# One transformer block on eight cores: embedding by matrix products, scores computed twice instead of turned probabilities, and bf16 transposes, with new static orders

### What is the reference?

```python
def cond(x, emb, W_emb, b_emb, g_norm, W_qkv, g_q, g_k, W_out):
    scale, shift = split(emb @ W_emb + b_emb, 2)
    xn = rms_norm(x, g_norm) * (1.0 + scale) + shift
    q, k, v = heads(xn @ W_qkv)
    q, k = rms_norm(q, g_q), rms_norm(k, g_k)
    attn = softmax(einsum('bhqd,bhkd->bhqk', q, k) * d ** (-0.5))
    o = einsum('bhqk,bhkd->bhqd', attn, v)
    return o + o @ W_out

def bitlinear(x, w):      # int8-like rows of x, ternary w scaled by 1 / mean|w|
    return einsum('bsd,hd->bsh', act_quant(x), weight_quant(w))

def ffn(x, w1, w2, w3):
    return bitlinear(silu(bitlinear(x, w1)) * bitlinear(x, w3), w2)

out = x + ffn(cond(x, cond_2048, ...), w1, w2, w3)
```

### What does the change do?

The embedding becomes matrix products of the conditioning vector (`emb`, `sum_e`). Scores are computed once with queries on partitions, only for the row maxima (`smax`, `max`), the negated maxima are transposed (`turn_m`, `keep_m`), and computed a second time with keys on partitions (`st`), with the maximum added by a further small product (`pick`). The exponential then writes the turned probabilities at once, 128x512 per instruction, so `turn_p` and `keep_p` are gone; the denominators come from products with ones (`den`; for the first half of the heads of a sum made by `pre`) and two VectorE transposes (`turn_d`). Activations are rounded to int16, cast to bf16 (`bf_y`, `bf_h`) and transposed as bf16. QKV weights arrive in eight pieces; six of the eight subtractions `w_lo` and six of the eight casts `w_hi` stand on GpSimd (two of six and none before); ten of the twelve `round` steps stand on GpSimd (six before). All orders and banks are new, the last tile of h is cut in four parts, and the output is stored in four pieces.

```diff
+SUMMED = (0,)
...
+PARTS = [(0, 0, 512), (0, 512, 512), (0, 1024, 384), (1, 0, 512), (1, 512, 512), (1, 1024, 256), (1, 1280, 128)]
...
 ORDER_TEXT = {
     "sp": """
-        load_x 0 / load_pack 0 / load_emb 0 / load_emb 2 / load_qkv 0 / load_qkv 1 / load_emb 1 / load_qkv 2
-        load_emb 3 / load_ffn 1 / load_qkv 3 / load_ffn 0 / load_qkv 5 / load_ffn 3 / load_qkv 4 / load_ffn 2
-        load_ffn 5 / load_ffn 7 / load_ffn 6 / load_out 0 / load_ffn 4 / load_ffn 9 / load_ffn 11 / load_ffn 8
-        load_ffn 10 / store 0 / store 1
+        load_x 0 / load_x 1 / load_emb 0 / load_emb 1 / load_qkv 0 / load_emb 2 / load_emb 3 / load_qkv 1 / load_qkv 2
+        load_qkv 3 / load_qkv 4 / load_qkv 5 / load_ffn 2 / load_ffn 1 / load_qkv 7 / load_ffn 3 / load_qkv 6
+        load_ffn 5 / load_out 0 / load_ffn 4 / load_ffn 6 / load_ffn 7 / load_ffn 0 / load_ffn 8 / load_ffn 11
+        load_ffn 9 / load_ffn 10 / store 1 / store 0 / store 3 / store 2
     """,
     "pool": """
-        x_lo 2 / x_lo 1 / w_lo 5 / w_lo 4 / round 2 / round 3 / round 1 / eye 0 / wout_hi 1 / eye 2 / wout_hi 0
-        wout_lo 0 / wout_lo 1 / eye 3 / wout_lo 3 / o_lo 0 / o_lo 1 / o_lo 2 / o_lo 3 / round 8 / round 11 / round 9
+        w_hi 0 / w_lo 0 / x_lo 0 / w_hi 1 / w_hi 2 / w_lo 2 / w_lo 3 / w_hi 5 / w_lo 5 / w_hi 7 / w_lo 7 / w_hi 6
+        w_lo 6 / eye 1 / eye 0 / eye 3 / wo_hi 0 / eye 2 / wo_lo 0 / wo_hi 2 / wo_hi 3 / wo_lo 1 / wo_lo 2 / pre 1
+        pre 3 / pre 0 / round 3 / round 0 / round 7 / round 2 / round 4 / o_lo 0 / round 5 / o_lo 1 / round 6 / round 8
+        round 10 / round 9
     """,
...
+        emb 0 / sum_e 0 / emb 1 / turn_x 2 / turn_x 0 / turn_x 1 / sum_e 1 / turn_x 3 / emb 2 / qb 1 / qb 0 / sum_e 2
+        emb 3 / qa 0 / qa 1 / sum_e 3 / qa 3 / qb 2 / qb 3 / qa 2 / qa 5 / qb 4 / qa 4 / qb 5 / qa 7 / qb 7 / qb 6
+        qa 6 / qa 8 / qa 11 / qb 8 / qa 15 / qa 13 / qb 10 / qb 9 / qa 14 / qb 11 / qa 9 / qb 14 / qb 13 / qb 15 / qa 10
+        qb 12 / qa 12 / turn_qk 0 / turn_qk 1 / qa 21 / qa 23 / qa 22 / smax 1 / qa 20 / qb 20 / qb 21 / qb 23
+        turn_qk 3 / qa 17 / qa 19 / smax 0 / turn_qk 2 / qb 18 / qb 19 / qa 16 / qb 22 / smax 2 / qb 17 / turn_m 0
+        qa 18 / qb 16 / smax 3 / st 1 / turn_m 1 / st 0 / st 2 / total 1 / pv 1 / total 0 / pv 0 / st 3 / den 0 / den 2
+        pv 2 / den 3 / pv 3 / ph 0 / ph 1 / pl 1 / pl 0 / ph 3 / ph 2 / pl 3 / pl 2 / ph 4 / pl 6 / pl 7 / ph 7 / ph 6
+        ph 5 / total 2 / turn_y 0 / pl 5 / pl 4 / gate_up 0 / gate_up 5 / gate_up 4 / gate_up 1 / turn_y 1 / gate_up 2
+        gate_up 3 / gate_up 6 / gate_up 8 / gate_up 7 / gate_up 9 / gate_up 10 / gate_up 12 / turn_h 2 / gate_up 11
+        gate_up 13 / turn_h 0 / out 2 / turn_h 1 / out 0 / out 1 / turn_h 6 / turn_h 5 / turn_h 3 / turn_h 4 / out 6
...
+                if name == "w_hi":
+                    pool.wait_ge(wqkv_loaded[k], 16)
+                    pool.tensor_scalar(unit(w_qkv_hi, k), unit(w_qkv_raw, k), 1.0, 0.0, ALU.mult, ALU.add)\
+                        .then_inc(READY[name]["pool"], 1)
+                elif name == "w_lo":
...
+                elif name == "pre":
+                    half, r = divmod(k, QUADS)
+                    for tk in range(TT):
+                        pool.wait_ge(*filled("qkv", 4 + tk))
+                        pool.wait_ge(*drained("st", QUADS * (2 * half + tk) + r))
+                    pool.tensor_tensor(probs_sum[:, r, :], probs_t[:, 2 * QUADS * half + r, :],
+                                       probs_t[:, 2 * QUADS * half + QUADS + r, :], ALU.add).then_inc(READY[name]["pool"], 1)
...
+                elif name == "keep_e":
+                    act.wait_ge(*filled("emb", k))
+                    act.copy(emb_part[:, k, :], bank[BANK["emb", k]][:, 0:2 * P]).then_inc(empty[BANK["emb", k]], 2)
...
                 elif name == "exp":
-
-                    t, _, _, col = group_of(k)
-                    use = ("scores", k)
-                    act.wait_ge(max_taken, count("dve", "max", k))
-                    if k >= SLOTS:
-                        act.wait_ge(*filled("turn_p", k - SLOTS))
-                    act.activation(probs[:, k % SLOTS, 0, :], bank[BANK[use]][:, 0:TOKENS], ACT.Exp,
-                                   bias=neg_max[:, t, col:col + 1], accum_out=den[:, t, col:col + 1])
-                    act.activation(probs[:, k % SLOTS, 1, :], bank[BANK[use]][:, TOKENS:2 * TOKENS], ACT.Exp,
-                                   bias=neg_max[:, t, col + 1:col + 2], accum_out=den[:, t, col + 1:col + 2])\
-                       .then_inc(empty[BANK[use]], 1)
-                elif name == "keep_p":
-                    act.wait_ge(*filled("turn_p", k))
...
+                    act.wait_ge(*filled("st", k))
+                    act.activation(probs_t[:, k, :], bank[BANK["st", k]][:, :], ACT.Exp)\
+                       .then_inc(empty[BANK["st", k]], 2)
...
+                elif name == "bf_y":
+                    act.wait_ge(*drained("proj", k))
+                    act.copy(y_b[:, k, :], y_i[:, k, :]).then_inc(READY[name]["act"], 1)
...
+                elif name == "emb":
+
+                    if count("pe", name, k) == 1:
+                        pe.wait_ge(pack_loaded, 16)
+                    pe.wait_ge(emb_loaded[k], 16)
+                    wait_free(name, k)
+                    for c in range(KC):
+                        ins = pe.matmul(bank[BANK[name, k]][HD * c:HD * c + HD, 0:2 * P], cond_cols[:, c, :],
+                                        emb_sb[:, k, c, :], start=True, stop=True)
+                    ins.then_inc(full[BANK[name, k]], 1)
+                elif name == "sum_e":
+
+                    if count("pe", name, k) == 1:
+                        pe.wait_ge(pick_made, 1)
+                    pe.wait_ge(*drained("emb", k))
+                    wait_free(name, k)
+                    for j in range(2):
+                        ins = pe.matmul(bank[BANK[name, k]][:, j:j + 1], emb_part[:, k, j * P:(j + 1) * P],
+                                        pick_col[:, 0:1], start=True, stop=True)
+                    ins.then_inc(full[BANK[name, k]], 1)
...
+                elif name == "smax":
+
+                    half, t = divmod(k, 2)
...
-                elif name == "turn_p":
-
-                    pe.wait_ge(*drained("scores", k))
+                elif name == "turn_m":
+                    for t in range(TT):
+                        for r in range(QUADS):
+                            pe.wait_ge(*drained("smax", QUADS * (2 * k + t) + r))
                     wait_free(name, k)
-                    for tk in range(TT):
-                        for j in range(2):
-                            at_ = (2 * tk + j) * P
-                            ins = pe.transpose(bank[BANK[name, k]][:, at_:at_ + P],
-                                               probs[:, k % SLOTS, j, tk * P:(tk + 1) * P], ident[:, :])
+                    for t in range(TT):
+                        ins = pe.transpose(bank[BANK[name, k]][:, t * P:(t + 1) * P], top[:, k, t, :], ident[:, :])
                     ins.then_inc(full[BANK[name, k]], 1)
-                elif name == "turn_d":
-
-                    t, half = divmod(k, 2)
-                    pe.wait_ge(den_inverted, count("dve", "invert", k))
-                    wait_free(name, k)
+                elif name == "st":
+
+                    half, tk = divmod(k, 2)
+                    for r in range(QUADS):
+                        wait_free(name, QUADS * k + r)
+                    for is_k in range(2):
+                        pe.wait_ge(*drained("turn_qk", 2 * half + is_k))
                     for c in range(2):
                         for r in range(QUADS):
-                            col = HALF * half + 2 * r + c
-                            ins = pe.matmul(bank[BANK[name, k]][HD * r:HD * r + HD, c * P:(c + 1) * P],
-                                            den_inv[:, t, col:col + 1].to_broadcast([P, HD]), ident[:, :],
-                                            start=True, stop=True)
-                    ins.then_inc(full[BANK[name, k]], 1)
-                elif name == "pv":
-
-                    for t in range(TT):
-                        pe.wait_ge(*drained("qkv", 4 + t))
-                    for r in range(QUADS):
-                        pe.wait_ge(*drained("turn_p", QUADS * k + r))
-                    wait_free(name, k)
+                            rows = slice(HD * r, HD * r + HD)
+                            use = (name, QUADS * k + r)
+                            pe.matmul(bank[BANK[use]][:, c * TOKENS:(c + 1) * TOKENS],
+                                      qk_t[rows, half, 1, c, tk * P:(tk + 1) * P], qk_t[rows, half, 0, c, :],
+                                      start=True, stop=False)
+                        if c == 0:
+                            pe.wait_ge(pick_made, 2)
+                            pe.wait_ge(*drained("turn_m", half))
+                        for r in range(QUADS):
```

(112 more changed lines are left out.)

703 lines of the change are left out of this document (352 added, 351 removed).

### What does the profiler show before the change?

One profiled execution on the slowest core, in us unless ns is written; L12 is line 12 of the kernel. 1 busy time (PEld: TensorE's weight loads), 2 busy tenths in 40 slices (PEclk: granted clock), 3 DMA queues, 4 the chain that ended last, 5 costly groups with the idle time before them and its releaser, 6 DMA issues.

```text
span 101.5 us, 1705 instructions; the slowest of 8 cores (93.9 to 101.5 us)
## 1 busy us (share of the span) xinstructions
PE 73.4 (72%) x546; PEld 51.8 (51%) x546; DVE 72.0 (71%) x162; ACT 68.8 (68%) x145; POOL 27.6 (27%) x28
## 2 busy tenths in 40 slices
PE   0006105999992599995768559999999997979870
PEld 0006004778880488773636447777766543544520
DVE  1043585999569403979994996796899789989820
ACT  5040209436479688799999898799899969993300
POOL 2000000706044531992954020300203293000000
PEclk9999999999987556999999985999999999999999
DMA  2989899999999999931999000000000000000202
GB/s 64 277 119 168 187 350 402 407 334 308 316 322 315 322 306 341 384 147 30 325 381 380 32 6 0 0 0 6 0 0 6 0 0 0 0 6 0 101 9 103
DMA packets 4025, 16.38 MB, mean 161 GB/s; under 512 B 432, under 2 KB 432, under 8 KB 3888
## 3 DMA queue, kind: packets, MB, share of 16 engines
q1 hardware_dynamic: 4016, 16.26, 50.2%
HBM read 15.74 MB, written 0.52 MB: 160 GB/s over the span
## 4 chain that ended last, share of the span: by engine, by line
PE 41%; DMA 28%; SPq 13%; ACT 5%; issue 5%; DVE 4%; DVEq 0%; ACTq 0%
DMA w_qkv_raw<-in_w_qkv 19%; DMA w_raw<-in_w 9%; PE bank L622 8%; PE bank L707 6%; PE bank L754 5%; PE bank L735 5%; SPq L352 5%; SPq L350 5%; PE bank L660 4%; PE bank L687 4%; SPq L361 3%; PE bank L634 2%; PE bank L671 2%; PE bank L648 2%; DVE neg_max L872 2%
## 5 line engine op out<-in xcount | busy, mean ns | idle before, releaser
L510 ACT ACTIVATE junk<-w_raw 128x1408 int8<-128x1408 f32 (+2 forms) x11 | 15.1, 1369 | 3.5 <-DMA w_raw<-in_w 3.4
L660 PE MATMUL bank<-ident,probs 128*128 128x128 f32 x64 | 9.7, 288 | 2.8 <-DVE o_f L900 2.2
L406 POOL TENSOR_SCALAR w_int<-w_raw,w_scale 128x1408 int16<-128x1408 f32 (+2 forms) x6 | 9.2, 1539 | 6.9 <-DVE w_scale L926 6.9
L735 PE MATMUL bank<-w_raw,y_t 128*128 128x512 bf16 (+1 forms) x48 | 10.4, 362 | 0.8 <-ACT y_t L530 0.8
L872 DVE TENSOR_REDUCE neg_max<-bank 128x2 f32<-128x512 f32 x16 | 10.4, 681 | 0.3 <-PE bank L648 0.3
L660 PEld LDWEIGHTS bank<-ident,probs 128*128 128x128 f32 x64 | 7.4, 147 | 5.3 <-ACT probs L485 3.7
L483 ACT ACTIVATE probs<-bank,neg_max 128x256 f32<-128x256 f32 x16 | 7.8, 484 | 1.6 <-DVE neg_max L872 1.6
L590 PE MATMUL bank<-w_qkv_hi,x_hi 128*128 128x512 f32 x12 | 4.6, 520 | 5.8 <-ACT w_qkv_hi L439 5.8
L380 POOL TENSOR_TENSOR x_lo<-scratch,x_hi 128x256 fp32r<-128x256 f32 x2 | 3.4, 1716 | 19.5 <-DVE x_hi L812 19.5
L398 POOL TENSOR_TENSOR x_lo<-o_f,x_hi 128x256 fp32r<-128x256 f32 x4 | 3.3, 821 | 19.2 <-DVE x_hi L904 16.4
L570 PE MATMUL bank<-ident,qk 128*128 128x128 f32 x8 | 1.9, 424 | 8.6 <-DVE qk L808 8.6
(11 more groups left out here) (125 smaller groups left out, 191.1 us busy)
## 6 DMA issues: line engine op xcount, KB each, us to landing
w_raw<-in_w SPq DMA_DIRECT2D x8, 704.0 KB, 22.0
w_qkv_raw<-in_w_qkv SPq DMA_DIRECT2D x6, 512.0 KB, 13.5
w_raw<-in_w SPq DMA_DIRECT2D x3, 768.0 KB, 9.0
emb_sb<-in_w_emb SPq DMA_DIRECT2D x4, 512.0 KB, 11.5
wout_raw<-in_w_out SPq DMA_DIRECT2D x1, 1024.0 KB, 24.9
x_in<-in_x SPq DMA_DIRECT2D x1, 512.0 KB, 4.2
w_raw<-in_w SPq DMA_DIRECT2D x1, 512.0 KB, 7.3
out<-x_in SPq DMA_DIRECT2D x2, 256.0 KB, 2.0
```

The lines of the kernel that those rows point to most:

```text
L406: pool.tensor_scalar(int_piece(k), flat(src), w_scale[:, m:m + 1], 0.0, ALU.mult, ALU.add)\
L510: act.activation(junk[:, n % 2, 0:flat(src).shape[1]], flat(src), ACT.Abs, accum_out=abs_part[:, k:k + 1]).then_inc(READY[name]["act"], 1)
L660: ins = pe.transpose(bank[BANK[name, k]][:, at_:at_ + P], probs[:, k % SLOTS, j, tk * P:(tk + 1) * P], ident[:, :])
L735: ins = pe.matmul(bank[BANK[name, k]][:, 0:width], y_t[:, q, t * P:(t + 1) * P], w[:, q, lo:lo + width], start=(q == 0), stop=(q == KC - 1))
```

### What were the times without the change?

| what | value |
| --- | --- |
| measured time | 107.79 us, median of 3 (106.28 to 108.6) |
| profiled execution | span of its slowest core 101.5 us; cores 93.9 to 101.5 us |
| TensorE (PE) busy | 73.4 us, 72% |
| VectorE (DVE) busy | 72.0 us, 71% |
| ScalarE (ACT) busy | 68.8 us, 68% |
| GpSimd (POOL) busy | 27.6 us, 27% |
| DMA | 16.38 MB; the loads are over in the 23rd of 40 slices |
| chain that ended last | PE 41%, DMA 28%, the SP queue's issuing 13%, ACT 5%, DVE 4% |

### Faster or slower?

Faster: a run takes 6.7% less time than it did.

The changed kernel took 100.44 us (median of 4, 99.53 to 100.65) where the kernel before took 107.35 us beside it (median of 4): a ratio of 0.933, with a 95% interval of 0.918 to 0.948. On another chip, run again unedited, it took 99.56 us against 103.82: 0.966 (0.953 to 0.979). So the gain is 4 to 7 us, and most of its spread is the kernel before, whose time differed by chip.

A forecast was written before the change was run, and what follows sets the result against it. VectorE and ScalarE were taken to bound attention, TensorE close behind, with weight waits before it. About 8 us off the path, 2 to 3 back, about 2 off the tail: net 7 to 8, from 107.8 to 100 us, range 94 to 107.

The forecast's parts named there:

- the sum behind it: Attention to end: about 8 us shorter path, 2 to 3 given back, about 2 off the tail, net 7 to 8 us.
- the change leaves things as they are: Ahead of attention: the kernel waits for weights, the same 16 MB with QKV pieces at nearly the same queue places; no gain.
- The embedding, which the prediction put at nothing: Ahead of attention: the embedding leaves VectorE, but most of it ran while weights were awaited; no gain counted.
- The vector engines bound attention, and taking 17 and 10 us off them gives 8: Between 40 and 80 us: some 17 us off ScalarE and 10 off VectorE should shorten the path by about 8 us.
- Roundings on GpSimd and the wait behind the maxima give 2 to 3 back: Attention and after: weight roundings on GpSimd at 1.5 us a piece and the first exponential's new wait cost 2 to 3 us.
- VectorE gets 10 us lighter: Between 40 and 80 us: 10 us come off VectorE, including 6.1 us for nine copies of turned probabilities.
- TensorE comes out about even: Attention: 9.7 us of probability transposes go, a second set of scores (4.7 us) and additions of maxima and denominators come.
- Idle TensorE is granted its lower clock, and the end comes at 111: After attention: late up weights behind GpSimd's ten roundings idle TensorE, lowering its clock; end about 111 us; slower at 0.10.
- The tail gives about 2: End of the kernel: bf16 turns and shorter last pieces take about 2 us off.

### Why was the prediction right in its time and wrong in its path?

The prediction said 100 us, range 94 to 107; the changed kernel took 100.44 us against 107.35 (ratio 0.933, interval 0.918 to 0.948), and 99.56 against 103.82 on another chip. The time was met by luck: the sum behind it put all its 7 to 8 us from attention on, and there the changed kernel is 2 us slower.

**The main cause.** The gain was made ahead of attention, where the prediction said that the change leaves things as they are. The first scores start at 40.1 us in the kernel before and at 35.8 and 35.5 us in the two profiles of the changed one (median core), and the end follows: from first scores to end the kernel before takes 56.5 us, the changed one 58.4 to 58.6. Two things make the scores early.

The first is TensorE's list. The new one sets Q's and K's turns and the first scores ahead of most V products; in the list of before V's first product stood there, waiting 3.1 to 4.6 us for its weight, and 19 more behind it. On core 7 of the kernel before, which kept its clock, the scores started at 37.3 us; against 35.5 and 35.8, that leaves 1.5 to 1.8 us for the list, an estimate from one core. It is read from the traces and was not run by itself.

The second is the clock. On the other seven cores of the kernel before TensorE was granted less (0.81 or 0.5) ahead of the scores, on six of them 0.5 from 31 to 34 us on, in that wait or behind it, and the median core lost some 2.8 us more (40.1 against 37.3). Of the 16 profiled cores of the changed kernel one had such a stretch. On one other chip, at equal mean clock (0.97 to 0.99), cores span 95.8 us before and 93.9 after, over all clocks 98.2 and 94.7: about 2 of 3.5 us are there at equal clock, and the rest goes with a clock that falls less often. (That core 7 spans 93.9 us, no longer than most of the changed kernel, whose two profiles have medians of 95.0 and 94.3 us: the division is rough.)

**The embedding, which the prediction put at nothing because it ran while weights were awaited.** That is true of the old order and false of the new one. With the embedding left out of the kernel before the time stayed (ratio 1.003, 0.993 to 1.013), since V's weight was still awaited ahead of the scores. With the embedding alone put back on VectorE in the changed kernel the first scores slid to 40.0 us, the time rose to 102.05 us, and the median core from 94.7 to 98.5 us, against 98.8 of the kernel before on that chip. So the early start carries the gain, and it needs the embedding on TensorE. Two things come back with it on VectorE: VectorE is 23.6 us busy of 26 between 10 and 36 us on the core looked at, against 18.6, and TensorE waits for it for 4 us on that core; and TensorE reaches its full rate (128x512 matmuls 0.23 us apart and not 0.43) at 28 to 32 us instead of 21 to 26. Their shares were not told apart.

**The vector engines bound attention, and taking 17 and 10 us off them gives 8.** This step failed. High busy shares in the stretch (22.4 and 23.5 us of 26) were taken for the path. With the copies of the turned probabilities left out, 10 us of VectorE and ScalarE, the kernel before did not get faster (105.9 us against 103.45); on the two cores whose clock did not fall in attention there, at most 1 us was gained. With turns and copies left out it gained 1.4 us, at mean clocks of 0.83 to 0.95. With each exponential split in two again (0.72 us a block in place of 0.48), the exponentials ended 3 us later and the changed kernel stayed at 99.84 us. ScalarE did lose the 17 us, 68.8 to 52.0 us busy; they were not on the path to the end. The exponentials do end 7.5 to 8 us earlier in the changed kernel (58.6 to 59.2 us against 66.6), but the gate products start 3 to 4 us later than before.

**Roundings on GpSimd and the wait behind the maxima give 2 to 3 back.** The direction was right, the size was too small as far as the runs tell. Without rounding and clipping of the gate and up weights the changed kernel took 94.92 us, 4.6 us less (5.6 on the median core), and its gate products began at 68.6 instead of 73.3 us. That is all that this work costs there, not only its move. In the kernel before four of its eight roundings ran at 35 to 45 us, beside attention's start, and the other four from 66 us on; in the changed one the sums of the last of these weights are complete behind the maxima only, and all rounding runs from 56 to 78 us. GpSimd's roundings are also not free for VectorE. Core 1 of the changed kernel, GpSimd and VectorE behind the last exponentials (start us, us, engine, line, what); L1016 is the clip, L986 attention's output times the inverse sums:

```profile
56.01 8.73 POOL L466 TENSOR_SCALAR w_int<-w_raw,w_scale 128x1408 int16<-128x1408 f32 x5
...
58.23 0.53 DVE L1016 TENSOR_SCALAR w_raw<-w_int 128x1408 bf16<-128x1408 int16 x1 [0.21 <-POOL w_int L466]
...
58.67 0.71 DVE L975 STREAM_TRANSPOSE den_col<-bank 128x512 f32<-128x512 f32 x1
...
60.33 1.43 DVE L1016 TENSOR_SCALAR w_raw<-w_int 128x1408 bf16<-128x1408 int16 x1
61.69 0.41 DVE L986 TENSOR_TENSOR x_mod<-bank,den_row 128x256 f32<-128x256 f32 x1
62.01 1.43 DVE L1016 TENSOR_SCALAR w_raw<-w_int 128x1408 bf16<-128x1408 int16 x1
...
63.36 0.40 DVE L986 TENSOR_TENSOR x_mod<-bank,den_row 128x256 f32<-128x256 f32 x1
```

While GpSimd rounds, from 56.0 to 64.7 us, two clips of 128x1408 take 1.43 us each, and both stand between the denominators and W_out. In the kernel before a clip takes 0.52 us. The one at 58.2 us, beside a rounding too, takes 0.53: it started 0.05 us behind the rounding's start, the two long ones 0.38 and 0.65 us behind, and each long one ended 0.38 us after the rounding that it had met. It is so on all 16 profiled cores of the changed kernel. In the same place of the kernel without those roundings VectorE goes through both halves at once:

```profile
58.73 0.71 DVE L977 STREAM_TRANSPOSE den_row<-den_inv 128x512 f32<-128x512 f32 x1
59.48 0.76 DVE L983 TENSOR_TENSOR x_mod<-bank,den_row 128x256 f32<-128x256 f32 x2
60.29 0.72 DVE L972 STREAM_TRANSPOSE den_col<-bank 128x512 f32<-128x512 f32 x1
61.04 0.25 DVE L974 RECIPROCAL den_inv<-den_col 128x16 f32<-128x16 f32 x1
61.32 0.71 DVE L977 STREAM_TRANSPOSE den_row<-den_inv 128x512 f32<-128x512 f32 x1
62.07 0.76 DVE L983 TENSOR_TENSOR x_mod<-bank,den_row 128x256 f32<-128x256 f32 x2
```

**VectorE gets 10 us lighter.** It was 74.8 us busy against 72.0. What came back is in part new work (weight sums 6.0 us against 1.8, the transposes of the denominators 2.8) and in part steps that took longer: set against the shortest record of the same form, all its steps together lose about 11 us in the changed kernel and 3 before, an estimate, while GpSimd's busy time rose from 27.6 to 48.7 us. The Trainium skill (SBUF — State Buffer, Terms) says that VectorE and GpSimd arbitrate for a shared pair of SBUF ports, which one of them holds for a full instruction. The trace agrees: the long clips (1.43 us against 0.52) ended 0.38 us behind GpSimd's rounding, while the maxima, which read PSUM, kept 0.68 us in both kernels, also beside GpSimd.

**TensorE comes out about even.** It did: 76.0 us against 73.4.

**Idle TensorE is granted its lower clock, and the end comes at 111.** The rival's mechanism was at work on a small scale. On every core of the changed kernel TensorE idles for about 3.0 us between the last product with V and W_out, and is then granted 0.5, which is 1.2 GHz, for 3.4 or 6.8 us. With that gap filled by idle turns the stretch vanished and the time was 98.4 us against 99.56 (median core 93.7 against 94.7). In the kernel before seven of eight cores were granted less in the QKV stage; filling two gaps there gave 103.64 to 102.08 us.

**The tail gives about 2.** From the end of the gate and up products to the end of the span the median core took 10.6 us before and 9.6 us after: 1.0 us.

Left open: which single order change lets the scores start early, how the early start divides between the order and the clock, and whether the lower clock beside attention is why leaving out the copies made the kernel before slower.

### What carries over to other kernels?

A stretch in which every engine is 80 to 90% busy need not hold the time: ask when its first instruction may start, and what stands ahead of it in an in-order list. Here products that nothing needed yet (V) waited for their weight in front of those that everything needed (Q and K turned, scores). Work moved to GpSimd can be paid for twice where VectorE works from SBUF at the same time (two clips of 1.43 us in place of 0.52 here), so move it where VectorE's path is slack. The last weights were prepared behind the stage that could hide them, and that cost up to 4.6 us. And before the clock is ruled out, look at how far apart equal matmuls start: a clock column of 1.00 can stand where nothing was recorded.

### What did the runs show of the hardware that was not expected?

- A VectorE instruction on SBUF can stretch by almost three times beside GpSimd (a 128x1408 int16 to bf16 clip 0.53 and 1.43 us on one core, both beside a rounding), and it matters which of the two started first; one that reads PSUM (128x512 maxima, 0.68 us) does not stretch.
- The clock column of the profile read 1.00 where 128x512 matmuls started 0.43 us apart, up to 30.1 us on core 6 of the kernel with the embedding back on VectorE; behind it they started 0.23 us apart.
- Records of ScalarE overlap: with the exponentials split in two with a sum each, a block's four records add up to 1.16 us (0.37, 0.20, 0.38 and 0.21), yet blocks follow each other at 0.72 us. Core 1 of that kernel:

```profile
47.38 0.37 ACT L541 ACTIVATE probs_t<-bank 128x256 f32<-128x256 f32 x1
47.65 0.20 ACT L541 ACTIVATION_READ_ACCUMULATOR probs_t<-bank 128x1 f32 x1
47.74 0.38 ACT L543 ACTIVATE probs_t<-bank 128x256 f32<-128x256 f32 x1
48.00 0.21 ACT L543 ACTIVATION_READ_ACCUMULATOR probs_t<-bank 128x1 f32 x1
...
48.10 0.39 ACT L541 ACTIVATE probs_t<-bank 128x256 f32<-128x256 f32 x1
```

- An idle gap of 3.0 us of TensorE was followed by the lower clock on all eight cores; with the gap at 0.7 us, as in the kernel with split exponentials, no core was granted less behind it.
